# A fused attention and feed-forward block: the output projection takes its input one batch later, and the scaling of the mixed values moves to GpSimd

### Which function is being tuned?

```python
x = rmsnorm(x) * (1 + scale) + shift           # scale, shift from quantized cond
residual = x
h = ada_norm(x, cond, ...)                     # layer norm, scaled and shifted by cond
q, k, v = heads(h @ wq + bq), heads(h @ wk + bk), heads(h @ wv + bv)
scores = einsum('bhqd,bhkd->bhqk', rotary(q), rotary(k)) / sqrt(HD)
attn = softmax(where(mask, scores, -inf))
out = einsum('bhqk,bhkd->bhqd', attn, v)       # "mixed values"
x = residual + out @ wo + bo
h = ada_norm(x, cond, ...)
return x + gelu(h @ ff_w1 + ff_b1) @ ff_w2 + ff_b2
```

### Which lines change?

The output projection stays where it is in TensorE's iteration, but iteration b now projects batch b - 2. The multiplication by `rbc` moves from VectorE (`normalise`) to the end of GpSimd's iteration (`scale_mixed`), still for b - 1. The cast, the subtraction and the residual are one iteration later: cast and subtraction of b - 2 early in iteration b, residual of b - 3. Both reads of the mixed values from DRAM stand in the iteration after their batch. The last two batches are projected inside feed-forward iterations 1 and 2, into the banks that the feed-forward uses for its output. More iterations are unrolled ahead of the hardware loop.

```diff
@@ pipeline
-            for b in range(-3, 2):
+            for b in range(-3, 4):
                 iteration(b, b % 2, b // 2)
-            with eng.Fori(0, (NB - 5) // 2) as i:
+            with eng.Fori(0, (NB - 8) // 2) as i:
                 for u in range(2):
-                    iteration(i * 2 + (2 + u), u, i + 1)
-            for b in range(2 + (NB - 5) // 2 * 2, NB):
+                    iteration(i * 2 + (4 + u), u, i + 2)
+            for b in range(4 + (NB - 8) // 2 * 2, NB):
@@ USES
-                (2, -1, by(x2_ready, 1, 1)), (1, 3, by(h_f, 1, 1))]
+                (2, -2, by(x2_ready, 1, 1)), (1, 3, by(h_f, 1, 1))]
@@ sync, iteration
                     maxima_to_stacks(par, 1)
+                get_mixed(b - 1, 1 - par, 0)
                 get_mixed(b - 1, 1 - par, 1)
...
                 put_mixed(b, par, 0)
-                get_mixed(b, par, 0)
@@ gpsimd
+            def scale_mixed(n):
+
+                if live(n):
+                    for c in range(KD):
+                        wait(pool, mix_in[c], 16 * (n + 1))
+                    wait(pool, rsum_in, 16 * KD * (n + 1))
+                    wait(pool, ont_ready, n)
+                    g.tensor_tensor(onf[:], on[:], rbc[:], ALU.mult).then_inc(on_f, 1)
@@ gpsimd, iteration
                     m.then_inc(vmask_ready, 1)
+                on_lower(b - 2)
                 add(0)
                 add(1)
...
-                on_lower(b - 1)
+                scale_mixed(b - 1)
                 if last(b):
                     rstd2(1)
@@ gpsimd, feed-forward
                 h2_lower(n + 1, 1 - par)
+                if isinstance(n, int) and n == 1:
+                    on_lower(NB - 1)
                 g_lower(n, par, 2)
...
             h2_lower(1, 1)
+            on_lower(NB - 2)
             g_lower(0, 0, 0)
             g_lower(0, 0, 1)
-            on_lower(NB - 1)
+            scale_mixed(NB - 1)
@@ vector
-            def normalise(n):
-
-                if live(n):
-                    for c in range(KD):
-                        wait(dve, mix_in[c], 16 * (n + 1))
-                    wait(dve, rsum_in, 16 * KD * (n + 1))
-                    wait(dve, ont_ready, n)
-                    v.tensor_tensor(onf[:], on[:], rbc[:], ALU.mult).then_inc(on_f, 1)
@@ vector, iteration
                 maxima(s, 0)
+                residual(b - 3)
+                on_upper(b - 2)
                 if last(b):
                     norm2(0)
-                residual(b - 2)
                 maxima(s, 1)
...
-                normalise(b - 1)
                 maxima(s, 6)
-                on_upper(b - 1)
@@ vector, feed-forward
-                if isinstance(n, int) and n == 1:
-                    residual(NB - 1)
                 g_upper(n, par, 0)
                 g_upper(n, par, 1)
+                if isinstance(n, int) and n in (1, 2):
+                    residual(NB - 3 + n, mb[2 * (n % 2)])
+                if isinstance(n, int) and n == 1:
+                    on_upper(NB - 1)
...
-            residual(NB - 2)
+            residual(NB - 3)
+            on_upper(NB - 2)
             invert(NB - 1)
...
             g_upper(0, 0, 1)
-            normalise(NB - 1)
-            on_upper(NB - 1)
@@ tensor, iteration
-                project_out(b, b - 1)
+                project_out(b, b - 2)
                 x_t(b, l)
@@ tensor, feed-forward
-                    if isinstance(n, int) and n == 1:
-                        if i == 1:
-                            project_out(NB, NB - 1)
-                        elif i == 2:
-                            pe.wait_ge(x2_ready, NB)
+                    if isinstance(n, int) and n in (1, 2) and i == 1:
+                        wait(pe, x2_ready, NB - 3 + n)
+                        wait(pe, y_ready, n - 1)
+                        project_out(NB, NB - 3 + n, mb[2 * par])
+                    if isinstance(n, int) and n in (2, 3) and i == 0:
+                        pe.wait_ge(x2_ready, NB - 3 + n)
                     ff2(n - 1, 1 - par, i // 2, i % 2)
```

More of the change, by code:

```diff
@@ L359, in iteration @@
                 put_mixed(b, par, 0)
-                get_mixed(b, par, 0)
             pipeline(sp, iteration)
             put_mixed(NB - 1, 1, 1)
+            get_mixed(NB - 1, 1, 0)
             get_mixed(NB - 1, 1, 1)
@@ L802, in on_upper, with residual @@
                     v.tensor_copy(onT[:, 0], onf[:]).then_inc(on_hi, 1)
-            def residual(n):
+            def residual(n, src=None):
                 if live(n):
@@ L808, in residual @@
                     x2 = X[:, bass.ds(n * NT, NT), :]
-                    v.tensor_tensor(x2, bank(U_WO)[:].rearrange("p (t n) -> p t n", t=NT), x2, ALU.add).then_inc(x2_ready, 1)
+                    v.tensor_tensor(x2, (bank(U_WO) if src is None else src)[:].rearrange("p (t n) -> p t n", t=NT), x2, ALU.add).then_inc(x2_ready, 1)
             def iteration(b, par, hb):
@@ L1071, in project_v, with project_out @@
                     a.then_inc(v_done, 1)
-            def project_out(b, n):
+            def project_out(b, n, dst=None):
                 if live(n):
                     wait(pe, ont_ready, n + 1)
-                    bank_free(pe, b, U_WO)
+                    if dst is None:
+                        bank_free(pe, b, U_WO)
                     for t in range(NT):
-                        o = bank(U_WO)[:, t * D:(t + 1) * D]
+                        o = (bank(U_WO) if dst is None else dst)[:, t * D:(t + 1) * D]
                         for k in range(KD):
```

### What did one profiled run look like?

The page is one execution under the profiler, slowest core; times in us unless marked ns, Lnnn a source line. Parts: engine busy times, 40 slices in busy tenths (PEclk is TensorE's granted clock), DMA queues, the critical chain, the costliest instruction groups (busy, mean ns, idle before and its releaser), DMA issues.

```text
span 640.7 us, 14358 instructions
## 1 busy us (share of the span) xinstructions
PE 569.6 (89%) x4957; PEld 461.5 (72%) x4957; DVE 442.7 (69%) x757; ACT 348.6 (54%) x646; POOL 355.7 (56%) x435
## 2 busy tenths in 40 slices
PE   2468899889989989989989999868899999999997
PEld 2145667666666666666666666637899999999997
DVE  7666888788788788788788887753465465554541
ACT  2124677677677677677677676666233334334331
POOL 6644655355455455455465464043676766767763
PEclk9777999999999999999999999989899999999999
DMA  8200012112112112112111111112000000000000
GB/s 274 106 1 1 7 39 77 52 45 79 51 43 77 50 48 72 50 55 65 50 60 60 36 61 53 61 36 69 18 34 17 17 33 16 16 33 16 16 34 34
DMA packets 34885, 31.42 MB, mean 49 GB/s; under 512 B 7267, under 2 KB 33523, under 8 KB 34853
## 3 DMA queue, kind: packets, MB, share of 16 engines
q1 hardware_dynamic: 34852, 30.99, 14.9%
HBM read 17.61 MB, written 12.85 MB: 48 GB/s over the span
## 4 chain that ended last, share of the span: by engine, by line
PE 48%; issue 20%; POOL 17%; DVE 11%; ACT 2%; DMA 1%; DVEq 0%; POOLq 0%; SPq 0%; ACTq 0%
PE mb L953 22%; PE s L953 17%; PE po L953 3%; POOL onT L399 3%; POOL tok L464 3%; POOL tok L465 3%; PE mb L1034 3%; DVE nmax L760 2%; POOL qk L441 2%; POOL rstd L476 1%; POOL X L428 1%; DVE rot L777 1%; ACT hf L660 1%; POOL var L473 1%; PE mb L1150 1%
## 5 line engine op out<-in xcount | busy, mean ns | idle before, releaser
L760 DVE TENSOR_REDUCE nmax<-s 128x4 f32<-128x1024 f32 x128 | 156.2, 1220 | 11.7 <-PE s L953 11.3
L545 ACT ACTIVATE prob<-s 128x1024 f32<-128x1024 f32 x128 | 132.2, 1033 | 47.5 <-PE s L953 47.2
L953 PE MATMUL s<-hT,tok 128*128 128x256 f32 x768 | 103.5, 285 | 0.0
L953 PE MATMUL mb<-w,qst 128*128 128x256 f32 x512 | 95.5, 284 | 2.2 <-POOL kst L510 2.2
L953 PEld LDWEIGHTS s<-hT,tok 128*128 128x128 f32 x768 | 96.5, 191 | 1.0 <-issue 1.0
L953 PE MATMUL mb<-wqkv,hT 128*128 128x512 f32 (+1 forms) x384 | 82.0, 356 | 0.0
L1034 PE MATMUL mb<-ident,tok 128*128 128x128 f32 x512 | 71.6, 284 | 11.4 <-POOL tok L466 10.3
L953 PEld LDWEIGHTS mb<-w,qst 128*128 128x128 f32 x512 | 79.5, 190 | 2.8 <-POOL kst L510 2.7
L441 POOL TENSOR_TENSOR qk<-rot 128x512 f32<-128x512 f32 x32 | 41.1, 1283 | 67.2 <-DVE rot L777 54.4
L1034 PEld LDWEIGHTS mb<-ident,tok 128*128 128x128 f32 x512 | 56.3, 143 | 30.2 <-issue 17.5
L953 PE MATMUL mb<-w,kst 128*128 128x256 f32 x256 | 72.5, 283 | 0.0
(11 more groups left out here) (136 smaller groups left out, 956.0 us busy)
## 6 DMA issues: line engine op xcount, KB each, us to landing
mixed<-oT SPq DMA_DIRECT2D x32, 256.0 KB, 2.1
X<-in_x SPq DMA_DIRECT2D x16, 256.0 KB, 2.9
on<-mixed SPq DMA_DIRECT2D x32, 128.0 KB
rbc<-rsums SPq DMA_DIRECT2D x32, 128.0 KB
out<-rot SPq DMA_DIRECT2D x16, 256.0 KB, 2.2
prob<-in_ada SPq DMA_DIRECT2D x2, 512.0 KB, 5.5
oT<-in_w SPq DMA_DIRECT2D x1, 1024.0 KB, 9.3
w_raw<-in_w SPq DMA_DIRECT2D x1, 1024.0 KB, 7.3
```

The lines of the kernel that those rows point to most:

```text
L545: nc.scalar.activation(prob[:, (p // 2) % 2, 2 * (p % 2):2 * (p % 2) + 2].rearrange("p j t n -> p (j t n)"), s2[:].rearrange("p j t n -> p ...
L760: v.tensor_reduce(dst[:, 8 * u:8 * u + 2, :, i:i + 1], s1[:], AX.X, ALU.max, negate=True).then_inc(maxed, 1)
L953: return nc.tensor.matmul(o, lhs, rhs, start=start, stop=stop, skip_group_check=True)
```

### What were the times without the change?

| | before |
|---|---|
| median of 3 runs | 642.95 us (640.74 to 643.32) |
| profiled execution, its time | 642.54 us |
| profiled execution, its span | 640.7 us |
| TensorE matmul (PE) busy | 569.6 us, 89% |
| VectorE (DVE) busy | 442.7 us, 69% |
| GpSimd (POOL) busy | 355.7 us, 56% |
| ScalarE (ACT) busy | 348.6 us, 54% |
| granted TensorE clock, mean | 0.973 of full |

### Faster or slower?

Faster: a run takes 1.4% less time than it did.

| | before | after |
|---|---|---|
| median | 643.13 us (640.74 to 646.61, 4 runs) | 634.59 us (632.70 to 635.02, 4 runs) |
| ratio after to before, 95% interval | | 0.9857 [0.9808, 0.9907] |
| span of the profiled execution | 640.7 us | 633.0 us |
| VectorE busy | 442.7 us | 436.7 us |
| GpSimd busy | 355.7 us | 368.4 us |

The change saves 8.5 us; 17 were forecast. The median lies 0.1 us beyond the slow end of the range, 621.5 to 634.5 us. Taken by the ratio from the 642.95 us that the prediction started from, it is 633.8 us, just inside. So the result stands at the edge of the range.

The account below looks back on a forecast made before the run. TensorE was taken to set the pace of the attention loop, about 23.9 us a batch. From 643 us, 16 (1.15 us times 14 iterations) and 1 at the end were subtracted: 626 us, range 621.5 to 634.5.

Parts of the forecast that it names:

- The forecast gain: Attention loop: a net 1.15 us an iteration over 14 iterations, 16 us.
- The wait for the mixed values goes: Attention loop: TensorE's 13 waits for GpSimd's lower half, 16.4 us between 100 and 400 us, vanish.
- The transpose of `xh` behind the projection just fits: Right behind the projection: xh ends near 305.6 to 306.1, the moved-up projection near 306.4.
- The multiplication costs GpSimd like its subtraction, 1.37 us: GpSimd's iteration: the added multiply costs 1.37 us, like the subtraction of the same shape; GpSimd is idle often enough.
- The cast moves into small gaps of VectorE at no cost of its own: VectorE's iteration: cast goes behind the residual into small gaps; 0.1 to 0.3 us allowed for xh and later maxima.
- The end of the kernel gains 1 us: Last projection: its 2.44 us wait goes, but matmuls behind it still need GpSimd's lower halves; about 1 us gained.
- The move of the multiplication to GpSimd: Near the end of VectorE's iteration: VectorE loses the 0.69 us scaling, GpSimd gets a multiply.
- The feared way to the slow side: Every iteration: GpSimd's multiply waits for the reciprocals' broadcast, holding back xh over 2.7 us; near 662 us; slower 0.03.

### Why was the prediction right in direction and short of the time?

The main cause of the measured outcome is a trade in each attention iteration. Taking mixed values one batch later removed TensorE's wait for them. The cast of those values, moved with them, then ran into GpSimd's addition of the output bias, took 1.23 instead of 0.42 us, and held up the maxima that TensorE needs. An iteration took 23.82 us before and 23.03 us after. With only the bias addition moved away from the cast it took 22.24 us, and the kernel 623.09 us, 20.6 us less than the kernel before beside it. So the change without the collision is worth 1.58 us an iteration, and the collision took back 0.79 us, half of it.

The forecast gain was 1.35 us for the wait less 0.2 us, 1.15 us an iteration; measured were 1.58 less 0.79, 0.79 us. Two errors worked against each other: the gain was sized 0.23 us too small (0.17 us of it is the wait itself, see below), and what takes it back 0.59 us too small. That the result still reached the edge of the range owes something to this.

- **The wait for the mixed values goes: right.** It had shown 16.4 us between 100 and 400 us and was absent after. Its size was taken from the idle time that the row printed, 1.35 us. By the starts of the matmuls it was 1.52 us: the projection began 1.85 us behind the start of the scores' matmuls before (304.31 and 306.16 us) and 0.33 us after (319.01 and 319.34 us).
- **The transpose of `xh` behind the projection just fits: right.** `xh` still took 1.68 us beside GpSimd's multiplication, but TensorE waited for it only once between 100 and 400 us, for 0.6 us.
- **The multiplication costs GpSimd like its subtraction, 1.37 us: right.** It took 1.28 us.
- **The cast moves into small gaps of VectorE at no cost of its own, with 0.1 to 0.3 us an iteration allowed for `xh` and the later maxima: this is the step that failed.** The later maxima cost 0.79 us an iteration, because the cast ahead of them took 1.23 instead of 0.42 us. The prediction had named the port that VectorE shares with GpSimd, but for `xh` alone. In the trace of before, GpSimd's bias addition already stood right behind the residual on VectorE (311.37 and 311.13 us), the place to which the cast was going. Moving the cast behind the third maxima also brought it back to 0.42 us, with an iteration of 22.24 us and a kernel of 625.52 us. The Trainium skill, in SBUF — State Buffer, section Who interferes with whom, says that a VectorE cast in its two-port mode and a GpSimd instruction take turns on one pair of ports, and whoever comes second is blocked whole; the traces agree: the cast began 0.32 us behind the addition and ended 0.27 us behind its end. Which mode the cast ran in no run here shows.
- **The end of the kernel gains 1 us: wrong for the end as a whole.** The waits around the first projection in the feed-forward, which this term priced, did shrink by 1.4 us. But the last attention iteration gave back 2.3 us. In it the residual and the cast now stand ahead of the feed-forward's first norm, and TensorE's wait for that norm grew from 3.04 to 5.38 us. With the old order restored in that iteration alone the wait was 3.73 us and the kernel took 633.30 us, a difference in time that the intervals don't resolve. The prediction had no term for this stage. The rest of the growth, 0.7 us, is TensorE arriving sooner behind VectorE's last maxima: 3.3 us after their end (406.74 to 410.05) instead of 4.0 us (418.44 to 422.46). Before, TensorE had waited 1.17 us for the mixed values while those maxima ran (until 418.34 us); after, a wait of 0.64 us for ScalarE's `prob` came up in its place (until 409.18 us). Most of the wait itself stood in both kernels: `xh` took 4.9 us there instead of 0.73 us, beside GpSimd's split of the feed-forward's weights (4.5 us), and no run moved that split.
- **The granted clock took about 2.2 us in the profiled run.** Behind that wait the same matmuls took 18.4 instead of 16.3 us, at a granted clock of 0.68 instead of 0.79. With the bias addition moved it was 0.88, behind a wait just as long (5.38 us), and with the old order in the last iteration 0.89. In the changed kernel TensorE ran at its lower level, 1.2 GHz, for 11.8 us behind the wait (415.4 to 427.2 us, granted clock 0.50), with the bias addition moved for 3.6 us (406.7 to 410.3 us). What sets this stays open, and so does how much of it is in the medians: the four runs of the changed kernel had mean clocks of 0.967, 0.967, 0.988 and 0.978 at 634.75, 634.43, 632.70 and 635.02 us.
- **The move of the multiplication to GpSimd, named as relief for VectorE near the end of its iteration, brought hardly anything.** With it back on VectorE and the rest of the change kept, the kernel took 636.20 us (ratio 0.9891 [0.9861, 0.9920], against 0.9857 [0.9808, 0.9907]). In both TensorE waited for maxima; without that wait the two places were not compared.
- **The feared way to the slow side, a multiplication that waits for its broadcast and holds up `xh`, did not come.** GpSimd began the multiplication right behind `rstd` (317.52 and 318.18 us).

The spans of the two profiled executions add up. The wait for `xh` in the last iteration was reached 12.4 us earlier: 7.9 us of it came in ten full iterations, 4.2 us before them, where one projection fewer runs, and 0.3 us after them. The longer wait cost 2.3, the lower clock 2.2. In the feed-forward the shorter waits around the first projection return 1.4 (the next transposes of `xh` start at 449.35 instead of 458.63 us, 9.3 us earlier), and the second projection, which before ran in the attention loop, costs 1.5 (the transposes after it start at 462.78 instead of 470.55 us). 12.4 - 2.3 - 2.2 + 1.4 - 1.5 = 7.8 us, against 7.7 measured (640.7 to 633.0).

### What carries over to other kernels?

When a cast or scaling on VectorE is moved, look not only at VectorE's idle time in the new place but at what GpSimd runs at that moment: beside a GpSimd instruction of 1.28 us a cast of 0.42 us became 1.23 us, and what stood behind it was on the path. If the time falls short, move the other engine's instruction before giving up the change; here moving the bias addition on GpSimd brought 11.5 us (634.59 to 623.09). Of the 11.6 us between the profiled spans, 8.7 are 11 iterations of 0.79 us and 2.8 the higher granted clock behind the wait for the feed-forward's first norm. And read the last, unrolled iteration of a pipeline by itself: an order that is free in the loop was not free there.

### What did the runs show of the hardware that was not expected?

- The idle time printed for a wait of TensorE understates it. For the wait on the maxima the row said 0.54 us, the starts of the matmuls said 0.71 us, and the iteration lengthened by 0.79 us; for the wait on the mixed values it said 1.35 us, the starts said 1.52 us, and the iteration without the new collision was 1.58 us shorter. Differences of starts, or of whole iterations, are the safer measure.
- The blocking also goes the other way. With the multiplication on VectorE, GpSimd's addition on 128x2 elements took 0.63 us, in its timeline of that kernel, while VectorE multiplied two operands from SBUF (319.58 to 320.27 us); with the multiplication on GpSimd it took 0.19 us.

```profile
319.70 0.63 POOL L475 TENSOR_TENSOR var<-mv,eps_ln 128x2 f32<-128x2 f32 x1 [0.88 <-DVE mv L871]
```

- `xh` in two instructions beside a GpSimd instruction of 1.28 us took 1.68 us, and 0.73 us without one. Beside one of 4.49 us it took 4.90 us. In the four collisions told here the blocked work lasted about what was left of the other instruction plus its own time, less 0.1 to 0.3 us: 0.96 + 0.42 against 1.23 us for the cast, 1.21 + 0.73 against 1.68 and 4.42 + 0.73 against 4.90 us for `xh`, 0.57 + 0.19 against 0.63 us for the addition. So the longer the other engine's instruction, the dearer the collision, whatever the size of the blocked one.
